# Re-ordering the attention pipeline: normalising one step ahead, other PSUM pairs, one wait for the scores

**Trace summary.** One profiled execution on the slowest core, in us unless ns is written; L12 is line 12 of the kernel. 1 busy time (PEld: TensorE's weight loads), 2 busy tenths in 40 slices (PEclk: granted clock), 3 DMA queues, 4 the chain that ended last, 5 costly groups with the idle time before them and its releaser, 6 DMA issues. The chain is left out here.

```text
span 646.0 us, 14232 instructions
## 1 busy us (share of the span) xinstructions
PE 543.1 (84%) x4139; PEld 472.3 (73%) x4140; DVE 477.9 (74%) x1197; ACT 283.8 (44%) x696; POOL 327.4 (51%) x390
## 2 busy tenths in 40 slices
PE   4879888989888999995689889986999999999600
PEld 1567676777767988894578668776999999999600
DVE  3779897878754499889576887756777777777578
ACT  3455545464545664552236244444444444444200
POOL 2167676767675454735037776720444444444500
PEclk9999999999999999997589989996999999999955
DMA  8431212121992321211237566776644444443297
GB/s 306 159 83 42 83 43 82 42 81 43 317 333 84 109 88 43 89 59 37 79 102 220 173 202 210 244 223 196 211 134 129 116 137 125 131 133 95 78 362 288
DMA packets 66386, 92.26 MB, mean 143 GB/s; under 512 B 8512, under 2 KB 55360, under 8 KB 66336
## 3 DMA queue, kind: packets, MB, share of 16 engines
q1 hardware_dynamic: 56176, 69.72, 35.9%
q0 software_dynamic: 6864, 18.88, 8.0%
q10 hardware_dynamic: 3296, 3.03, 1.4%
HBM read 53.69 MB, written 35.82 MB: 139 GB/s over the span
## 5 line engine op out<-in xcount | busy, mean ns | idle before, releaser
L1922 POOL DMA_INDIRECT results<-yb,xe x79 | 75.8, 959 | 109.3 <-DVE yb L2001 107.6
L1566 POOL DMA_INDIRECT dispatched<-rows,slot x64 | 68.5, 1071 | 34.5 <-issue 14.9
L2054 PE MATMUL bank<-wgu_hi,xT_hi 128*128 x158 | 59.9, 379 | 5.3 <-DVE xT_lo L1982 5.3
L1995 DVE TENSOR_TENSOR e_hT_lo<-bank,e_hT_hi 128x256 fp32r<-128x256 f32 x79 | 33.5, 424 | 33.4 <-ACT e_hT_hi L1955 32.8
L2054 PE MATMUL bank<-wgu_lo,xT_hi 128*128 x158 | 52.4, 332 | 0.0
L2054 PE MATMUL bank<-wgu_hi,xT_lo 128*128 x158 | 52.4, 331 | 0.0
L720 DVE TENSOR_TENSOR probs<-bank,causal 128x512 f32<-128x512 f32 x64 | 42.1, 682 | 8.2 <-PE bank L897 8.2
L585 POOL TENSOR_TENSOR orms<-omse,neghalf 128x16 f32<-128x16 f32 x16 | 46.7, 2920 | 1.6 <-POOL omse L582 0.6
L1955 ACT CAST e_hT_hi<-bank 128x256 fp32r<-128x256 f32 x79 | 29.4, 373 | 41.1 <-PE bank L2064 41.0
L1950 ACT ACTIVATE e_sg<-bank 128x176 f32<-128x176 f32 x79 | 25.1, 318 | 50.0 <-PE bank L2054 50.0
L1788 PE MATMUL bank<-h3T_hi,wsg_hi 128*128 128x512 f32 x88 | 37.2, 423 | 5.7 <-DVE hid L1707 2.5
(11 more groups left out here) (234 smaller groups left out, 1856.3 us busy)
## 6 DMA issues: line engine op xcount, KB each, us to landing
dispatched<-fill SPq DMA_DIRECT2D x20, 520.0 KB, 8.7
xe<-dispatched SPq DMA_DIRECT2D x79, 130.0 KB, 2.3
trig<-t_trig SPq DMA_DIRECT2D x16, 512.0 KB, 3.7
stage<-expert_gu SPq DMA_DIRECT2D x16, 352.0 KB, 3.5
wgu_hi<-results SPq DMA_DIRECT2D x11, 512.0 KB, 7.5
xt<-L_attn_x SPq DMA_DIRECT2D x32, 128.0 KB, 2.9
wgu_lo<-results SPq DMA_DIRECT2D x5, 512.0 KB, 16.0
x_rows<-h_all SPq DMA_DIRECT2D x16, 128.0 KB, 2.0
```

What stands on the lines that cost most here:

```text
L1566: pool.indirect_dma_start(out=dram["dispatched"], out_offset=bass.IndirectOffsetOnAxis(ap=slot[:, k, t:t + 1], axis=0), in_=rows[:, t, :], ...
L1922: pool.indirect_dma_start(out=dram["results"], out_offset=bass.IndirectOffsetOnAxis(ap=xe[r][:, E:E + 1].bitcast(INT), axis=0), in_=yb[:, ...
L1995: nc.vector.tensor_tensor(hT[1][:, q, :], hT_bank[p][:, 0:2 * P], hT[0][:, q, :].bitcast(F32), ALU.subtract).then_inc(S["h_lo"], 1)
L2054: mm = nc.tensor.matmul(gu_bank[p][:, 0:GU], xT[xn_][:, p, k, :], wgu[wn][:, k, e, :], start=(k == 0 and i == 0), stop=(k == KB - 1 and i ...
```

**Timings so far.**

- median of three runs: 652.9 us (652.58 to 652.91)
- profiled execution, its own time: 648.15 us
- its span, first to last instruction: 646.0 us
- PE busy: 543.1 us, 84%
- DVE busy: 477.9 us, 74%
- POOL busy: 327.4 us, 51%
- ACT busy: 283.8 us, 44%
- granted TensorE clock, mean: 0.938

**Task.**

```python
h = _layernorm(x) * (1 + ca) + sa
# retention
n = rms(h, retn_norm_w)
q, k, v, g = n @ q_w, n @ k_w * scaling, n @ v_w, n @ g_w          # 16 heads of 16
qr, kr = theta_shift(q, sin, cos), theta_shift(k, sin, cos)
qk = einsum('bhsd,bhtd->bhst', qr, kr) * mask                      # causal decay mask
qk = qk / clip(abs(sum(qk, -1)), 1.0)
o = rms(einsum('bhst,bhtd->bhsd', qk, v_h))
x2 = h + (silu(g) * o) @ out_w
# then rms of x2, the MLP, and the experts
```

**Change tried.** Work is moved by one step: tile t is normalised in step t, and its h is transposed and projected in step t+1; all that follows moves with it, so lags grow by one and there is one more step, `body(NT)`, before the tail. Each engine's order is new. POOL's additions of epsilon become instructions of their own (`add_eps`), so other work can stand between the addition and the power. `HEAD` goes from 8 to 10. The banks are paired otherwise: scores in 4, 5, 6 and 3, `b_o` alone in 1, `b_hT` with `b_qk` in 7, `b_out` with `b_x2T` in 2. A second scratch row `junk2` takes the square of x2. The number and size of the arithmetic instructions of a tile stay as they are.

```diff
-    b_hT, b_qk, b_vg, b_qkT, b_st, b_o, b_oTT, b_yT, b_out, b_x2T = [bank[n] for n in (7, 5, 2, 3, 0, 1, 6, 4, 6, 2)]
-    b_s = [bank[n] for n in (4, 5, 3, 1)]
+    b_hT, b_qk, b_vg, b_qkT, b_st, b_o, b_oTT, b_yT, b_out, b_x2T = [bank[n] for n in (7, 7, 5, 3, 0, 1, 6, 4, 2, 2)]
+    b_s = [bank[n] for n in (4, 5, 6, 3)]
...
+        body(NT, NT % 2, lambda lag: lag >= 1)
-    HEAD = 8
+    HEAD = 10
```

ACT (the old order is above):

```diff
+            if isinstance(t, int) and t >= 1:
+                high_weights(t - 1)
+            if live(3): square_o(t - 3, q)
+            if live(2): evacuate_q(t - 2, p)
+            if live(2): evacuate_k(t - 2, p)
+            if live(1): split_hT(t - 1, q)
+            if live(0): square_h(t, p)
+            if live(5): scale_x2(t - 5, q)
+            if live(4): square_x2(t - 4, p)
+            if live(5): split_x2T(t - 5, q)
+            if isinstance(t, int) and t == 1:
+                keep_mod(1)
+            if live(1): gate(t - 1, q)
+            if live(0): scale_h(t, p)
             if live(2): evacuate_oT(t - 2, p)
             if live(3): split_yT(t - 3, q)
+            if live(1): value(t - 1, q)
```

POOL:

```diff
             if live(0): rstd_x(t, p)
+            if live(5): rms_x2(t - 5, q)
+            if live(3): mean_o(t - 3, q)
+            if live(0): square_mean(t, p)
+            if live(3): rms_o(t - 3, q)
             if live(0): rms_h(t, p)
-            if live(2): rms_o(t - 2, p)
-            if live(2): scale_o(t - 2, p)
-            if live(3): rms_x2(t - 3, q)
-            if live(0): rope_add(t, p)
+            if live(3): scale_o(t - 3, q)
+            if live(4): square_mean2(t - 4, p)
+            if live(1): rope_add(t - 1, q)
```

DVE:

```diff
         def mask(t, b):
-            dve.wait_ge(S["sc_ps"], per(4, t))
-            wait(dve, S["o_ps"], per(1, t - 1))
+            if b == MASKS[0]:
+                dve.wait_ge(S["sc_ps"], per(4, t))
+                wait(dve, S["o_ps"], per(1, t - 1))
...
+        MASKS = (2, 1, 3, 0)
             if live(0): centre(t, p)
+            if live(4): split_yT(t - 4, p)
+            if live(3): update_state(t - 3, q)
+            if live(3): largest(t - 3, q)
             if live(0): modulate(t, p)
...
+            if live(3): gate_o(t - 3, q)
+            if live(3): denominator(t - 3, q)
+            if live(3): mean_square_o(t - 3, q)
+            if live(3): squared_denominator(t - 3, q)
+            if live(4): residual(t - 4, p)
+            if live(1): split_hT(t - 1, q)
+            if live(2):
+                for b in MASKS:
+                    mask(t - 2, b)
+            if isinstance(t, int) and t >= 1:
+                low_weights(t - 1)
+            if live(1): rope(t - 1, q)
+            if live(5): split_x2T(t - 5, q)
```

PE (`retain` no longer waits for mask 3; `scores` waits for `og`, `v`, `sg` and `kT`; the transposes of q, k and of o lose their second wait):

```diff
+            if number == 2:
+                pe.wait_ge(S["mod_sb"], 3)
+            if number == 4:
                 pe.wait_ge(S["wo_lo"], 1)
+            if live(3): transpose_o(t - 3, q)
+            if live(2): transpose_qk(t - 2, p)
+            if live(1): transpose_h(t - 1, q)
+            if live(4): project_out(t - 4, p)
+            if live(2): retain(t - 2, p)
+            if live(2): scores(t - 2, p)
+            if live(5): transpose_x2(t - 5, q)
+            if live(1): project_qk(t - 1, q)
+            if live(1): project_vg(t - 1, q)
...
+            if live(2): attend(t - 2, p)
+            if live(3): transpose_y(t - 3, q)
+            if live(2): state_update(t - 2, p)
```

More of the change, by code:

```diff
@@ L899, in scores, with transpose_x2, project_qk, project_vg @@
                             mm.then_inc(S["sc_ps"], 1)
+        def transpose_x2(t, p, behind=1):
+            pe.wait_ge(S["x2r"], per(1, t))
+            pe.wait_ge(S["x2"], per(1, t + behind))
+            wait(pe, S["x2_lo"], per(1, t - 1))
+            for k in range(KB):
+                tr = nc.tensor.transpose(b_x2T[:, k * P:k * P + P], x2r[:, p, k * P:k * P + P], ident[:, :])
+            tr.then_inc(S["x2T_ps"], 1)
+        def project_qk(t, p):
+            pe.wait_ge(S["hT_lo"], per(1, t))
+            for k in range(KB):
+                mm = product3(b_qk[:, :], [a[:, p, k, :] for a in hT], [w[:, k, 0:512] for w in wq], k == 0, k == KB - 1)
+            mm.then_inc(S["qk_ps"], 1)
+        def project_vg(t, p):
+            wait(pe, S["m1"], per(1, t - 1))
+            for k in range(KB):
+                mm = product3(b_vg[:, :], [a[:, p, k, :] for a in hT], [w[:, k, 512:1024] for w in wq], k == 0, k == KB - 1)
+            mm.then_inc(S["vg_ps"], 1)
+        def attend(t, p):
+            for pair in ((2, 1), (0, 3)):
+                pe.wait_ge(S[f"m{pair[0]}"], per(1, t))
+                pe.wait_ge(S[f"m{pair[1]}"], per(1, t))
+                for c in range(KB):
+                    for row in pair:
+                        for e in range(2):
+                            h = 8 * c + 2 * row + e
+                            strip = STRIP * (h % 4)
+                            mm = nc.tensor.matmul(b_o[strip:strip + STRIP, (h // 4) * P:(h // 4) * P + P], vpad[:, p, h, :],
+                                                  probs[:, 4 * row + 2 * c + e, :], start=False, stop=(pair[0] == 0 and c == 1), skip_group_check=True)
+            mm.then_inc(S["o_ps"], 1)
+        def transpose_y(t, p):
+            pe.wait_ge(S["y"], per(1, t))
+            for k in range(KB):
+                tr = nc.tensor.transpose(b_yT[:, k * P:k * P + P], y[:, p, k * P:k * P + P], ident[:, :])
+            tr.then_inc(S["yT_ps"], 1)
         def state_update(t, p):
-            pe.wait_ge(S["v"], per(1, t))
-            pe.wait_ge(S["qk"], per(1, t))
-            wait(pe, S["state"], per(1, t - 1))
             for a in range(2):
@@ L992, in tensor @@
+            if live(3): transpose_y(t - 3, q)
+            if live(2): state_update(t - 2, p)
         pipeline(nc.tensor, body)
-        of(transpose_y, NT - 3)
+        of(transpose_o, NT - 2)
         of(transpose_qk, NT - 1)
-        of(transpose_o, NT - 2)
+        of(project_out, NT - 3)
+        of(retain, NT - 1)
+        of(scores, NT - 1)
         of(transpose_x2, NT - 4)
+        mlp.ahead.first_product(0)
+        of(attend, NT - 1)
         of(state_update, NT - 1)
-        of(scores, NT - 1)
@@ L1000, in tensor @@
-        of(project_out, NT - 3)
-        mlp.ahead.first_product(0)
-        of(retain, NT - 1)
-        of(attend, NT - 1)
         mlp.ahead.first_product(1)
@@ L1348, in first_product @@
         if n == 0:
-            pe.wait_ge(before["hT_lo"], NT)
+            pe.wait_ge(before["rope"], 3 * NT)
         elif n == 1:
```

255 lines of the change are left out of this document (89 added, 166 removed).

**Forecast.** A ring of waits, no engine full, was taken to bound the kernel. Terms -7.8 - 3.7 - 0.3 + 0.84 - 1.2 = -12.2 us took 652.9 to 640.7, range 635 to 648.

**After the run.** Run time went down by 2.3%.

The changed kernel takes 636.28 us (median of four runs, 634.12 to 641.68) against 652.74 us of the kernel before in the same session: a ratio of 0.977, 95% interval 0.974 to 0.980. Timed again in five runs beside the first experiments it was 638.21 against 653.76, ratio 0.976 (0.973 to 0.978). So it is 15.5 to 16.5 us faster, where 12.2 were forecast. The profiled execution took 636.92 us, its span is 635.1.

What follows compares the result with a forecast made beforehand.

Steps and rivals of the forecast that it cites:

- the three waits: TensorE's waits in a loop step: 0.26 before q and k transposes, 0.86 before scores, 0.28 before projections; all go.
- The loop step: Eight retention steps without weight preparation: from 10.37 to 9.4 us each, -7.8 us in all.
- the ring of POOL's queue: POOL's in-order work, from rope's addition through modulate and `mean_o` to the next: 9.4 us, setting the loop step.
- The cover of the transposes: TensorE's 5.5 us from scores to q and k transposes hides masks, rope and addition, 5.36, with 0.15 to spare.
- The cover of the scores: h's transposes, output projection and retain, with q and k transposes 2.4 us, hide ACT's copies, ready after 2.15.
- The steps with weight preparation: Six retention steps ahead of the loop: from 11.01 to 10.4 us each, -3.7; the first step -0.3.
- The start: Wait for the modulation's third part moves ahead of the first q and k transposes: +0.84 us.
- The tail: Last q and k transposes to the MLP's third hidden product: POOL's chain starts earlier, -1.2 us (0 to -2.37).
- nothing in the way: Rival: TensorE alone sets the step, 9.0 in the loop and 10.0 before; -19.4, 633.5 us; chance 0.12.
- likeliest case: The forecast itself, chance 0.58: 640.7 us, own range 637 to 644 for steps of 9.0 to 9.8.
- POOL's ring, lengthened: Rival: shared port adds 0.33 in two places, loop step 10.06; -6.9, 646.0 us; chance 0.17.
- Slower: Rival: x2's transposes, in front of the projections, wait for late modulate; loop step 10.7; +4.6, 657.5 us; chance 0.09.

Runs made afterwards that it cites:

- e4_same_step: Changed kernel with normalising, h's transposes and split back in the step of the projections, other changes kept: 651.65 us, ratio 0.999 to the kernel before.
- e3_retain_late: Changed kernel with retain moved back behind the projections, ahead of attend, in all steps: 635.73 us, ratio 0.975 to the kernel before.
- e5_pool_load: Changed kernel with two more one-column powers on POOL per step, ahead of the addition for x2: 638.26 us, ratio 0.977 to the kernel before.
- e9_thin_out: Changed kernel without the two low-half matmuls of each piece of the output projection: 632.49 us, ratio 0.970 to the kernel before.
- e7_one_before: Changed kernel with one of a step's two DVE weight preparation instructions moved ahead of the masks: 631.32 us, ratio 0.968 to the kernel before.
- e1_modsb: Changed kernel with TensorE's wait for the modulation's third part moved behind the first q and k transposes: 637.72 us, ratio 0.975 to the kernel before.
- e2_low_after_rope: Changed kernel with DVE's weight preparation moved behind rope: 641.6 us, ratio 0.981 to the kernel before.

**Why the prediction was right and where it was off.**

**What bounds the kernel** was right: a ring of waits, and the three waits went. `e4_same_step` shows that the step ahead removes the one for hT, `e3_retain_late` that retain's new place removes the one before the scores; what removed the one before the transposes was not tried by itself.

**The loop step** is where the forecast failed: "The sum is 9.4. That is above TensorE's 9.00 [...] so I take 9.4 for a loop step." It is 8.93: TensorE works all through it, and the ring over rope is level with it. What failed is the size of one term, the ring of POOL's queue. It measures 136.46 - 134.03 = 2.43 to modulate (DVE's row above; 2.53 forecast), 137.85 - 136.46 = 1.39 to `omse` (1.6 forecast), 4.48 to the end of the last addition (5.27 forecast): 8.3 and not 9.4. The largest error is the last part: gaps of the earlier trace rows in which POOL waited for its own previous result were kept, and the instructions that the change puts into those gaps were added on top. `e5_pool_load` confirms it from the other side: 1.04 more of POOL's work cost 0.39. The term is 71.45 - 82.98 = -11.5, not -7.8.

**The cover of the transposes**, put at 0.15, is there, but smaller: by the load rows above and `e5_pool_load` it is 0.02 to 0.08. The wait is gone, as forecast, but hardly any room is left: 8.93 is the time of two paths at once. The 0.16 that `e9_thin_out` got back for 0.48 is another room, that of retain behind the copy of q.

**The cover of the scores** was right, and retain is the piece that carries it (`e3_retain_late`: 9.34 without it).

**The steps with weight preparation** came out at 10.46 for 10.4, -3.3 for -3.7, the first at 10.45 for 10.4; that the ring runs over the masks, weight preparation and rope is shown by `e7_one_before`, which took out one instruction of 0.68 and got 0.56 to 1.02 a step. The pair's 1.56 was a price with POOL's scaling in it: in the first profile of the changed kernel one pair takes 1.71, where one instruction alone takes 0.68.

**The start**: the wait, forecast at +0.84, costs +0.83 (2.55 against 1.72 from the modulation's matmuls), and `e1_modsb` takes it out again. What the forecast did not have lies ahead of it, in the projections: they began at 17.37 to 18.22 in the ten runs with this order there, against 18.05 before, and the lower level added 1.7 to 1.9 in the two profiles of the changed kernel. So the first transposes moved by +1.9 and +2.6 in these two, and by +0.2 to +0.9 in the seven runs at the upper level. Why the level was lower in three profiles and not in the others is open.

**The tail** gave -1.49 for -1.2, by the chain named: POOL's chain is earlier by that, and ACT's wait of 2.4 in it stays. The stretch from the last transposes to the end, with the tail in it, did not shrink in this pair of profiles (464.05 against 463.63), and its scatter is larger than the term.

With a start at full speed, as in `e5_pool_load` and `e7_one_before` to `e9_thin_out` (23.11 to 23.23 against 22.65), the sum is -11.5 - 3.3 - 0.2 + 0.5 - 1.5 = -16.0; the two timings gave -16.5 and -15.6, though how their executions started is known of the profiled ones alone. The profiled execution itself was 648.15 - 636.92 = 11.2 us faster. It lacks some 2.1 by its start, 1.2 by the slower clock of one step and 1.9 in what follows the tail, and that it comes so near to the forecast's 12.2 is chance.

**The rivals.** The loop went as in *nothing in the way*, the steps with weight preparation as in the forecast; the time lies between the two, in the first timing just under the likeliest case's own range, in the second within it. *POOL's ring, lengthened*: the power beside modulate took 0.54 in the loop and modulate 0.48, both as before, so nothing was lengthened there. Where DVE's weight preparation overlaps POOL, things are lengthened, and the rows of `e2_low_after_rope` and `e7_one_before` show one pattern: the one that starts first keeps its time, the other ends after it (0.68 kept and 1.27 grown to 1.65; 0.62 kept and 0.68 grown to 1.16, 0.19 to 0.64). The Trainium skill (SBUF — State Buffer, Who interferes with whom) is borne out there, in who waits too. It is not borne out for POOL's powers where they start first: the 2.92 of `e7_one_before` did not hold the DVE instruction of 0.68 that started 0.18 behind it, and the 0.54 did not hold modulate. So the hold of up to 0.54 a step that was worked out for the power beside modulate did not come. *Slower*: no wait of TensorE at x2's transposes appeared.

**What to carry to other kernels.**

When an in-order queue is re-ordered, don't carry over the gaps of its old order: an instruction that depends on nothing may fit into the gap between two that depend on each other, and only its excess counts. A piece of work that covers a wait in one kind of step can lie in the critical ring of another kind, so a written-out start and a loop may want different orders. And before an engine is called the bound because it is always busy, take some of its work out, counted by the distance of starts and not by the durations shown. Where a row merges two instructions, look at each alone before saying which one waited.

**Unexpected.**

The clock level of the first projections differed between executions of the same order: 4.74 and 4.53 us for the stretch against 2.89. In the first of these the profile gives a granted clock of 0.57, in the other 1.00, though its rows show the same 0.63 us for a matmul; the durations tell the level there, and the clock column does not. The stretch from the last q and k transposes on, which most of the edits don't touch, varied from 462.9 to 468.3 us between executions, more than most of these edits are worth.
